# Batch 0's keys from rounded halves, and new orders of work, in a fused cross-attention and soft mixture-of-experts kernel

## What was changed

It has four parts.

1. `first_keys` for channels 0 to 127 uses `product` on halves, as channels 128 to 255 already did.
2. The splits it needs (`first_context_lo(0)`, `key_weight_lo(0)`) move from GpSimd to the head of VectorE's order; `context_lo(1)` moves to VectorE too, `ones_row` back to the middle of its order, and one `normalise_dispatch` from GpSimd to VectorE.
3. The list of banks, the split of the moves between ScalarE and VectorE, and the orders of calls on TensorE, ScalarE, VectorE and GpSimd are new.
4. Batch 1's result is stored from ScalarE's queue and no longer from SyncE's, which keeps batch 0's.

```diff
@@ TURNS, ACT_MOVES, DVE_MOVES: new orders, banks and owners of moves
@@ sync
-        for b in range(B):
-            sp.wait_ge(s_sum, b + 1)
-            sp.dma_start(out[b], acc[:, b, :]).then_inc(s_out, 16)
+        sp.wait_ge(s_sum, 1)
+        sp.dma_start(out[0], acc[:, 0, :]).then_inc(s_out, 16)
         sp.wait_ge(s_out, 16 * B)
@@ tensor
         def first_keys(c, i):
             cut = slice(i * P, i * P + P)
-            if c == 0:
-                pe.wait_ge(s_ctx_in[0], 16)
-                pe.wait_ge(s_k_in[0], 16)
-                pe.matmul(take_turn("k", 0, i)[:, 0:MP], w_s[WK][:, 0, cut], cT[0][:, 0, :], start=True, stop=False)
-                return
-            pe.wait_ge(s_c0_lo[1], 1)
-            pe.wait_ge(s_wk_lo[1], 1)
-            product(turn_bank("k", 0, i)[:, 0:MP], [
-                (ww[WK][:, 0, 1, cut], ww[WK][:, 1, 1, cut], cT_hi[0][:, 1, :], cT_lo[0][:, 1, :])], first=False
-                ).then_inc(s_made, 1)
+            pe.wait_ge(s_c0_lo[c], 1)
+            pe.wait_ge(s_wk_lo[c], 1)
+            dst = take_turn("k", 0, i) if c == 0 else turn_bank("k", 0, i)
+            mm = product(dst[:, 0:MP], [
+                (ww[WK][:, 0, c, cut], ww[WK][:, 1, c, cut], cT_hi[0][:, c, :], cT_lo[0][:, c, :])],
+                first=c == 0, last=c == DC - 1)
+            if c == DC - 1:
+                mm.then_inc(s_made, 1)
@@ order on tensor, the head of it
         first_keys(1, 1)
         first_keys(1, 2)
+        project_q(0)
         first_keys(1, 3)
-        project_q(0)
-        project_q(1)
         project_k(1)
         scores(0, 0)
         scores(0, 1)
+        project_q(1)
+        project_v(1, 1)
+        project_k(0)
+        scores(0, 2)
@@ order on tensor, ahead of the routing
+        attend_values(1, 1)
+        transpose_x2(0)
         project_out(1, 0)
-        attend_values(1, 1)
-        transpose_embeddings(1)
-        transpose_embeddings(0)
         project_out(1, 1)
-        transpose_x2(0)
-        transpose_embeddings(3)
-        transpose_embeddings(2)
         route_logits(0, 0)
@@ order on scalar, the head of it and around the first expert
         first_context_hi(1)
+        move_keys(0, 0)
         move_x()
         context_hi(1)
+        move_keys(0, 1)
         weight_hi(WV)
...
+        combine_exps(0, 0)
         down_hi(1)
-        dispatch_exps(1, 1)
-        move_rowmax(0)
-        move_slots(0, 2)
-        move_dispatch(1, 0)
-        move_slots(0, 3)
-        combine_exps(0, 0)
-        down_hi(2)
-        move_slots(1, 1)
+        move_slots(1, 0)
+        move_rowmax(1)
+        combine_exps(0, 1)
         move_dispatch(1, 1)
@@ end of scalar
+        act.wait_ge(s_sum, B)
+        act.dma_start(out[1], acc[:, 1, :]).then_inc(s_out, 16)
@@ order on vector, the head of it
-        ones_row()
+        first_context_lo(0)
+        key_weight_lo(0)
         statistics_x()
         key_weight_lo(1)
         first_context_lo(1)
         norm_x()
-        move_keys(0, 0)
-        move_keys(0, 1)
-        move_keys(0, 2)
+        context_lo(1)
         move_queries(0)
         weight_lo(WV)
+        pair_max(0, 0)
+        embedding_statistics(0)
+        pair_max(0, 1)
+        embedding_statistics(2)
         move_queries(1)
@@ order on gpsimd, the head of it
-        first_context_lo(0)
-        key_weight_lo(0)
         one_over_std_x()
-        context_lo(1)
-        scale_gain()
         residual_input()
```

More of the change, by code:

```diff
@@ L583, in _ @@
         scores(0, 1)
-        project_v(0, 0)
[L585 to L590, removed]
+        project_q(1)
+        project_v(1, 1)
+        project_k(0)
+        scores(0, 2)
+        project_k(2)
+        project_k(3)
+        scores(0, 3)
+        project_v(0, 0)
+        transpose_probs(0, 2)
+        scores(1, 0)
+        project_v(1, 2)
+        scores(1, 1)
         project_v(0, 2)
-        scores(1, 0)
+        transpose_probs(0, 1)
         transpose_probs(0, 0)
[L594 to L597, removed]
         scores(1, 2)
         transpose_probs(0, 4)
-        transpose_probs(0, 3)
[L601 to L606, removed]
+        project_v(0, 1)
+        project_v(1, 0)
+        transpose_probs(0, 5)
+        scores(1, 3)
+        transpose_probs(1, 0)
+        attend_values(0, 0)
+        transpose_probs(0, 3)
+        transpose_probs(1, 2)
+        transpose_embeddings(0)
+        project_out(0, 0)
+        attend_values(0, 1)
         transpose_probs(1, 1)
-        attend_values(0, 1)
-        transpose_probs(1, 2)
+        transpose_embeddings(1)
+        project_out(0, 1)
         transpose_probs(1, 5)
+        attend_values(1, 0)
         transpose_probs(1, 4)
-        project_out(0, 0)
-        attend_values(1, 0)
         transpose_probs(1, 3)
-        project_out(0, 1)
+        transpose_embeddings(2)
+        transpose_embeddings(3)
+        attend_values(1, 1)
+        transpose_x2(0)
         project_out(1, 0)
-        attend_values(1, 1)
-        transpose_embeddings(1)
-        transpose_embeddings(0)
         project_out(1, 1)
-        transpose_x2(0)
-        transpose_embeddings(3)
-        transpose_embeddings(2)
         route_logits(0, 0)
@@ L627, in _ @@
         route_logits(1, 0)
+        transpose_dispatch(0, 0)
         route_logits(1, 1)
-        transpose_dispatch(0, 0)
         transpose_maxima(0)
         transpose_dispatch(0, 1)
+        spread_rowmax(0)
         gather_slots(0, 0)
-        spread_rowmax(0)
         gather_slots(0, 1)
@@ L797, in _ @@
         first_context_hi(1)
+        move_keys(0, 0)
         move_x()
         context_hi(1)
+        move_keys(0, 1)
         weight_hi(WV)
-        move_keys(0, 3)
         move_keys(1, 1)
+        move_keys(0, 2)
         exps(0, 0)
         exps(0, 1)
+        move_keys(1, 0)
+        move_keys(0, 3)
         move_keys(1, 2)
-        move_values(1, 1)
         exps(0, 2)
-        move_keys(1, 0)
+        exps(0, 3)
+        move_keys(1, 3)
+        move_values(0, 0)
+        exps(1, 0)
+        move_probs(0, 2)
+        exps(1, 1)
+        move_probs(0, 0)
         move_values(0, 2)
-        exps(0, 3)
-        move_probs(0, 0)
-        exps(1, 0)
+        exps(1, 2)
         move_values(0, 1)
-        exps(1, 1)
-        move_probs(0, 3)
-        exps(1, 2)
+        move_probs(0, 4)
+        move_probs(0, 5)
+        move_values(1, 0)
         exps(1, 3)
+        move_attended(0, 1)
+        move_probs(1, 1)
         down_hi(0)
-        move_probs(1, 0)
-        move_attended(0, 1)
-        move_probs(1, 2)
         move_probs(1, 5)
+        move_embeddings(1)
         move_attended(1, 0)
+        move_probs(1, 3)
+        move_embeddings(3)
         move_attended(1, 1)
[L825 to L828, removed]
         dispatch_exps(0, 0)
@@ L831, in _ @@
         dispatch_exps(1, 0)
-        down_hi(1)
-        dispatch_exps(1, 1)
-        move_rowmax(0)
-        move_slots(0, 2)
-        move_dispatch(1, 0)
-        move_slots(0, 3)
-        combine_exps(0, 0)
-        down_hi(2)
-        move_slots(1, 1)
+        move_dispatch(0, 1)
+        dispatch_exps(1, 1)
+        move_slots(0, 0)
+        move_dispatch(1, 0)
+        combine_exps(0, 0)
+        down_hi(1)
+        move_slots(1, 0)
+        move_rowmax(1)
+        combine_exps(0, 1)
         move_dispatch(1, 1)
         combine_exps(1, 0)
-        combine_exps(0, 1)
         combine_exps(1, 1)
         hidden_gate(0)
+        move_slots(1, 2)
         hidden_hi(0)
         hidden_gate(1)
+        down_hi(2)
+        move_slots(0, 3)
         hidden_hi(1)
-        down_hi(3)
         hidden_gate(2)
         hidden_hi(2)
+        down_hi(3)
         hidden_gate(3)
@@ L1083, in _ @@
         norm_x()
-        move_keys(0, 0)
-        move_keys(0, 1)
-        move_keys(0, 2)
+        context_lo(1)
         move_queries(0)
         weight_lo(WV)
+        pair_max(0, 0)
+        embedding_statistics(0)
+        pair_max(0, 1)
+        embedding_statistics(2)
         move_queries(1)
[L1090 to L1093, removed]
+        pair_inv(0, 0)
+        pair_inv(0, 1)
         embedding_statistics(4)
-        pair_inv(0, 0)
-        move_keys(1, 3)
+        pair_max(0, 2)
+        move_values(1, 1)
         embedding_statistics(6)
-        pair_max(0, 2)
-        pair_inv(0, 1)
-        move_values(0, 0)
+        pair_max(0, 3)
+        pair_inv(0, 2)
         embedding_variance()
-        pair_inv(0, 2)
-        pair_max(0, 3)
         pair_max(1, 0)
-        move_probs(0, 1)
         pair_inv(0, 3)
         pair_max(1, 1)
+        move_values(1, 2)
         pair_inv(1, 0)
-        move_values(1, 2)
+        move_probs(0, 1)
         pair_max(1, 2)
-        move_probs(0, 4)
         pair_inv(1, 1)
-        move_probs(0, 2)
+        pair_inv(1, 2)
         pair_max(1, 3)
-        pair_inv(1, 2)
-        move_probs(0, 5)
-        move_values(1, 0)
+        move_probs(1, 0)
         move_attended(0, 0)
+        move_probs(0, 3)
+        move_probs(1, 2)
+        move_embeddings(0)
```

(45 more changed lines are left out.)

## The program it belongs to

```python
x = x + xattn(layernorm(x), ctx)     # x: 16 x 112 x 256, ctx: 16 x 375 x 256
x = x + soft_moe(layernorm(x))

# xattn: 8 heads of 64
q, k, v = x @ Wq, ctx @ Wk, ctx @ Wv                  # to 512 columns
out = softmax(q k^T / 8) v @ Wo + bo

# soft_moe: 16 experts of 64 slots each
x, se = layernorm_gb(x), layernorm_gb(slot_embeds) * scale
logits = einsum('bnd,esd->bnes', x, se)
dispatch = softmax(logits, over n);  combine = softmax(logits, over all e, s)
slots = einsum('bnd,bnes->besd', x, dispatch)
hidden = gelu(slots @ Wg + bg) * (slots @ Wu + bu)    # 256 -> 512
eout = hidden @ Wd + bd                               # 512 -> 256
out = einsum('bns,bso->bno', combine, eout)
```

## Baseline

| quantity | before |
|---|---|
| median of 3 runs | 168.63 us (168.59 to 168.69) |
| the profiled execution's own time | 168.22 us |
| its span, on the slowest core (core 4) | 166.5 us |
| spans of the eight cores | 163.6 to 166.5 us |
| TensorE matmul busy | 156.4 us, 94% |
| VectorE, ScalarE, GpSimd busy | 90.5, 78.9, 68.2 us |
| share of TensorE in the chain that ended last | 90% |
| TensorE busy from 17.0 to 55.0 us | 37.96 of 38.00 us |
| its wait ahead of the second batch's routing logits, at 60.28 us | 1.30 us, for a move by VectorE |

### Profiler output for the unedited kernel

How to read it: one execution, slowest core, us unless ns; L and a number is a source line. 1 busy time by engine, 2 the same in 40 slices (tenths; PEclk the granted TensorE clock), 3 DMA queues, 4 the chain that set the end, 5 groups by cost and what they waited for, 6 DMA issues and landing times.

```text
span 166.5 us, 3748 instructions; the slowest of 8 cores (163.6 to 166.5 us)
## 1 busy us (share of the span) xinstructions
PE 156.4 (94%) x1174; PEld 137.3 (82%) x1174; DVE 90.5 (54%) x222; ACT 78.9 (47%) x197; POOL 68.2 (41%) x91
## 2 busy tenths in 40 slices
PE   5299999999999969999999999999999999999992
PEld 4259776657988967477999999999999999999991
DVE  0063697558337638963646625767456263554453
ACT  3226165756522558596464435644463446452400
POOL 1263147769821133970041146515634465156000
PEclk9999999999999999999999999999999999999999
DMA  4889999302907880000019799998998998660001
GB/s 52 222 277 232 324 321 346 149 0 49 352 14 230 248 334 15 2 0 0 4 31 351 265 337 285 308 329 248 321 362 287 262 345 325 227 249 0 0 0 55
DMA packets 6578, 32.28 MB, mean 194 GB/s; under 512 B 736, under 2 KB 3392, under 8 KB 4384
## 3 DMA queue, kind: packets, MB, share of 16 engines
q1 hardware_dynamic: 6272, 31.53, 57.6%
q10 hardware_dynamic: 288, 0.52, 1.1%
HBM read 31.82 MB, written 0.23 MB: 193 GB/s over the span
## 4 chain that ended last, share of the span: by engine, by line
PE 90%; DMA 4%; ACT 2%; issue 1%; DVE 1%; DVEq 0%; ACTq 0%
PE banks L504 34%; PE banks L315 8%; PE banks L317 7%; PE banks L316 7%; PE banks L379 4%; PE banks L414 4%; PE banks L566 4%; DMA w_raw<-in_Wk 4%; PE banks L459 3%; PE banks L487 3%; PE banks L340 3%; PE banks L427 3%; PE banks L438 2%; PE banks L363 2%; PE banks L406 1%
## 5 line engine op out<-in xcount | busy, mean ns | idle before, releaser
L504 PEld LDWEIGHTS banks<-slots,weights_raw 128*128 128x128 f32 x512 | 59.1, 192 | 1.4 <-issue 1.0
L504 PE MATMUL banks<-slots,weights_raw 128*128 128x128 f32 x512 | 59.8, 275 | 0.3 <-ACT slots L676 0.3
L1265 POOL TENSOR_TENSOR down_halves<-weights_raw,down_halves 128x512 fp32r<-128x512 f32 x30 | 37.6, 1276 | 48.3 <-ACT down_halves L676 48.3
L1053 DVE SCALAR_TENSOR_TENSOR hidden<-banks,col_in,gate 128x128 f32<-128x128 f32 x64 | 18.0, 345 | 24.4 <-PE banks L504 24.4
L770 ACT ACTIVATE gate<-banks,col_in 128x128 f32<-128x128 f32 x64 | 18.3, 369 | 12.5 <-PE banks L504 12.4
L676 ACT ACTIVATE hidden_hi<-hidden 128x512 fp32r<-128x512 f32 x15 | 9.4, 630 | 29.2 <-DVE hidden L1053 27.0
L315 PE MATMUL banks<-down_halves,hidden_hi 128*128 128x256 f32 x60 | 18.2, 303 | 0.0
L317 PE MATMUL banks<-down_halves,hidden_lo 128*128 128x256 f32 x60 | 16.9, 282 | 0.0
L316 PE MATMUL banks<-down_halves,hidden_hi 128*128 128x256 f32 x60 | 16.9, 282 | 0.0
L866 DVE TENSOR_TENSOR hidden_lo<-hidden,hidden_hi 128x512 fp32r<-128x512 f32 x15 | 10.4, 692 | 10.3 <-ACT hidden_hi L676 10.2
L676 ACT ACTIVATE down_halves<-weights_raw 128x1024 fp32r<-128x1024 f32 x15 | 15.7, 1044 | 0.0
(11 more groups left out here) (122 smaller groups left out, 232.3 us busy)
## 6 DMA issues: line engine op xcount, KB each, us to landing
weights_raw<-in_experts SPq DMA_DIRECT2D x16, 1536.0 KB, 8.9
bd_row<-in_bd SPq DMA_DIRECT2D x16, 128.0 KB, 9.4
se_in<-in_slot_embeds SPq DMA_DIRECT2D x1, 1024.0 KB, 8.3
w_raw<-in_Wk ACTq DMA_DIRECT2D x2, 256.0 KB, 6.4
Wq_s<-in_Wq SPq DMA_DIRECT2D x1, 512.0 KB, 5.3
w_raw<-in_Wv SPq DMA_DIRECT2D x1, 512.0 KB, 5.3
Wo_s<-in_Wo SPq DMA_DIRECT2D x1, 512.0 KB, 8.8
ctxT<-in_ctxT SPq DMA_DIRECT2D x2, 188.0 KB, 5.7
```

The source lines that it names most:

```text
L504: mm = pe.matmul(dst[:, f * R:f * R + R], wraw[:, e % RING, first:first + P], expert_slots(c, e), start=c == 0, stop=c == DC - 1)
L1053: done = dve.scalar_tensor_tensor(out=hid[:, e % 2, f, :], in0=bank(GATE_UP_BANKS[UP])[:, f * R:f * R + R], scalar=bias_of(e, UP, f), in1= ...
L1265: done = pool.tensor_tensor(wd[:, e % DOWN_RING, 1, part], source, raw(wd[:, e % DOWN_RING, 0, part]), ALU.subtract)
```

## Measured

Slower: a run takes 2.0% more time than it did.

The changed kernel took 171.94 us (171.67 to 172.24, four runs) beside 168.61 us for the kernel before, 3.3 us more: ratio 1.0197, 95% interval 1.0169 to 1.0225. On the slowest core the span grew from 166.5 to 170.6 us.

The account below looks back on a forecast made before the run. TensorE was taken to bound the kernel. A start loss of 0.2 us, less 0.3 (first-expert wait), 0.1 (precision order) and 0.1 (second store), gave -0.3 us: 168.3 us, range 167.2 to 169.4.

Parts of the forecast that it names:

- TensorE bounds the kernel, so a shift of its start moves the end nearly one for one: From first key product to last store, TensorE works almost without a gap, so a later start or removed work moves the end.
- The start is 1.4 us later, and with the cheaper products and a partly fixed rise of the clock 0.2 us are lost: Batch 0's first keys: wait for weight splits, about 1.4 us; twelve rounded products replace eight full-precision pieces; net 0.2 us lost.
- a rise that moves: Batch 0's first keys: if TensorE's clock rise moves with the later start, net 1.4 - 0.8 = 0.6 us lost.
- one that stays: Batch 0's first keys: if TensorE's clock rise stays where it was, net 0.2 us gained.
- The new orders give some back: Orders and store together: 0.3 us at the first expert, 0.1 us from precision order, 0.1 us at the second store.
- The wait of 0.30 us before the first expert should go: Before the first expert: the slots ending the wait no longer stand behind ScalarE's weight split; 0.3 us gained.
- One order fewer of full-precision ahead of rounded work, 0.1 us: TensorE's order: one case fewer of full-precision work ahead of rounded work, perhaps 0.1 us gained.
- The second store, 0.1 us: Kernel's end: the second store need not follow the first on one queue, where both issues take 0.82 us; about 0.1 gained.
- The gap at the second batch's routing input stays: Second batch's routing input: the gap remains because that batch's maxima still stand ahead of the move; no gain counted.
- The way to the other side, 169.2 us, by the clock and by a late move of the queries: Strongest opposite case: clock rise moves on the slowest core and queries hold TensorE; 169.2 us; slower by over 0.2% given 0.28.
- The clock's half: Part of the opposite case: on the slowest core, the clock's rise moves with the later start.
- The queries' half: Part of the opposite case: the second query move, behind two embedding statistics, holds TensorE for 0.3 us more.

## Looking back

### Why the prediction was wrong

I forecast 168.3 us; the kernel took 171.94 us, outside the range and on the other side. The kernel before took 168.61 us.

The main cause of the measured outcome: the new orders of calls make TensorE wait, while its work stays the same (156.4 us busy before, 156.1 us after). With the new orders and full-precision keys the kernel took 169.92 us beside 168.07 us, 1.9 us more. The largest single piece is the order of two calls on GpSimd. The new order runs the low half of the first down weight (two subtractions, 2.5 us) right behind the inverse deviation of batch 0, just when VectorE makes the routing input from that deviation. VectorE's instruction then takes 2.31 us in place of 0.48 us. With those two calls swapped in the kernel before and nothing else changed, it took 170.55 us beside 168.68 us, 1.9 us more; with the two subtractions moved behind GpSimd's dispatch normalisations in the changed kernel, its trace has 1.1 us less between the transposes of x and the routing.

The second cost is the rounded start, that the first keys must wait until their weight is split. In the traces it is 0.8 us, 6.06 us in place of 5.26 us from the rounding of the key weight to the transposes of x. The kernel with the rounded start alone took 169.70 us beside 168.07 us, 1.6 us more, but only 0.93 us of that are at the start of its trace. Another 0.69 us are at its end, where its last store lands 2.65 us after its issue and not 1.96 us; the changed kernel, whose second store goes through another queue and lands in 1.90 us, has none of that.

Point by point:

- *TensorE bounds the kernel, so a shift of its start moves the end nearly one for one.* Right: with the rounded keys alone, the later stretches up to the first expert kept their lengths, 42.11 and 18.07 us against 42.04 and 18.08 us.
- *The start is 1.4 us later, and with the cheaper products and a partly fixed rise of the clock 0.2 us are lost.* The mechanism was right; the term was mis-sized, 0.2 us for 0.8 us in the changed kernel's trace (0.9 us with the rounded keys alone). The first product comes 1.55 to 1.57 us after ScalarE begins with the weight, by core; on the slowest core the two splits take 0.61 and 0.69 us, and 0.26 us lie between and behind them where 0.1 us was forecast. The clock's rise did move with it: it came some 2.9 to 5.5 us after the first key product before, by core, and 2.9 to over 4.8 us after it in the changed kernel. So most or all of the cheaper products ran at the lower clock, 0.31 us apart. I averaged 0.6 us lost, with a rise that moves, and 0.2 us gained, with one that stays, though nothing in the rows favoured the second.
- *The new orders give some back.* This step failed, and it is the larger part of the miss. The forecast had 0.5 us gained by the orders and the store. With the new orders, the new store and full-precision keys the kernel took 169.92 us beside 168.07 us: they cost 1.9 us together. The start at its measured 0.8 us would have turned the sign too, but to a loss of only 0.3 us. I had costed each moved call by the length it had in its old place, and had looked at TensorE's order alone. What a moved call on GpSimd does to the VectorE instruction beside it was not in the sum.
- *The wait of 0.30 us before the first expert should go.* It became 0.40 us. The reason was misread: before, ScalarE's weight split ended just as TensorE's gather of the last slots did, and held nothing. What the first expert waits for is the gather and then the move, which took 0.60 us on ScalarE and takes 0.69 us on VectorE, idle for 1.00 us before it. Another 0.37 us of waiting is new at the spread of the row maxima, which now stands ahead of a gather that used to cover it.
- *One order fewer of full-precision ahead of rounded work, 0.1 us.* No run measures this term alone; with all the rest of the orders it is part of the 1.9 us lost.
- *The second store, 0.1 us.* Right: the two issues span 0.72 us in place of 0.81 us, and from TensorE's last product to the end it takes 3.00 us in place of 3.14 us.
- *The gap at the second batch's routing input stays.* Right: 1.30 us before; 0.96 us and 0.21 us on either side of the same transpose after.
- *The way to the other side, 169.2 us, by the clock and by a late move of the queries.* The clock's half came true. The queries' half came on two cores, one of which waits 1.53 us and one 0.37 us at the scores near 23 us. By the profile they wait for the exponentials; the maxima for these and the query move both stand behind VectorE's embedding statistics there, which waited 2.21 and 1.06 us for the embeddings to land. The way lacked both larger waits.

A third cost was not thought of at all. VectorE now makes the second expert's low hidden half, itself 1.54 us in place of 0.69 us beside a GpSimd subtraction, before it adds up the first expert's outputs. The load that waits for those outputs is issued 2.5 us later. With VectorE's old order for the first three experts the changed kernel's ratio to the kernel before was 1.0102 in place of 1.0170, some 1.1 us less, and no core waited for weights.

The single effects don't add. The late subtraction moved away takes the changed kernel to 169.75 us (beside 168.07 us), full-precision keys to 169.92 us, both to 169.47 us. With all three costs undone it was still 1.0065 (1.0033 to 1.0097) of the kernel before, and the waits left by the new orders are most of that: 0.6 us ahead of the routing and 0.3 us behind it. One part of the overlap is seen: the late store of the kernel with rounded keys alone, 0.7 us, which the changed kernel does not have. With the subtraction moved away, full-precision keys saved only 0.3 us, and with early loads as well 0.2 us (169.79 to 169.56 us). For the rest I take it that the time is that of the slowest of eight cores, and that waits for weights strike single cores in single executions; that is argued and not shown. With the subtraction moved and the loads early, two cores of one trace still waited 1.2 and 1.3 us for weights, and in the kernel before with its two calls swapped two cores waited 0.2 and 0.3 us, so late loads are not their only cause.

### What to carry to other kernels

When an order of calls is changed, list for each moved call on GpSimd what VectorE does at that time: here an instruction of VectorE that reads two tiles of SBUF took 2.31 and 2.57 us in place of 0.48 us, until GpSimd's run of subtractions had ended, and it stood on the critical path. Take the stretches of a trial kernel's trace up to its last store before its time is put down to the one thing that was changed: here 0.7 of 1.6 us were a store at the other end. A move of an engine off the critical path can shift when buffers come free, so read the issue times of the loads along with the waits of the busiest engine. And where a new order should close a gap, read whether the call that is moved away is what held the wait, and which engine ends it afterwards.

### What the runs showed of the hardware

VectorE's scalar-tensor-tensor with both tensors in SBUF (112x256) took 0.48 us alone, 2.31 us when it began 0.47 us into GpSimd's pair of subtractions, and 2.57 us when it began 0.20 us into it, each time ending 0.3 us after the pair. The subtractions kept their 1.25 us each. The Trainium skill, page "SBUF — State Buffer", section "Who interferes with whom", says that a VectorE instruction with two SBUF inputs contends with a GpSimd instruction that reads SBUF. The traces here agree with that, 2.31 and 2.57 us against 0.48 us. They show too that the second subtraction, issued straight behind the first, also went ahead of the waiting VectorE instruction.

The profile's clock row shows 9 (90% or more of the full clock) in every slice but the last of the changed kernel, while key products of 376 columns start 0.31 us apart at first and 0.17 us apart later. For the first microseconds of TensorE's work, the spacing of equal products is what tells which of the two levels, 1.2 or 2.4 GHz, it had.
